# Linear attention: key blocks turned by TensorE in PSUM instead of by VectorE and a trip through DRAM

## The chip, the core and the metric

The kernel runs on one core of a Trainium2 chip. The metric is the device time of one execution in microseconds (us); lower is better. The engines are named as in the profile: PE is TensorE (PEld is its weight load, which overlaps it), DVE is VectorE, ACT is ScalarE, POOL is GpSimd, and SP is the engine whose queue starts most transfers. PSUM is the memory that PE writes to, SBUF the working memory. TensorE's clock has two levels, 1.2 and 2.4 GHz; the profile gives the granted clock as a share of the higher one.

## What is computed

Two transformer layers over x of shape (4, 1024, 256): softmax attention, a latent mixture of experts, a gated linear attention, and a mixture of experts with a capacity. The change lies in the third alone. Cut to what matters, the reference for one head (16 heads of width 128) is:

```python
qkv = silu(hidden @ w_qkv)                     # q, k, v
def step(kv, blk):                             # over blocks of the sequence
    qi, ki, vi = blk
    inter = (qi * q_decay) @ kv
    intra = ((qi @ ki.T) * diag_decay) @ vi
    kv = block_decay * kv + (ki * k_decay).T @ vi
    return kv, inter + intra
o = rmsnorm(o) * rms_weight * sigmoid(hidden @ w_gate)
out = o @ w_out
```

The kernel uses blocks of 128 positions. The update of `kv` sums over the positions of a block, so its key operand must have positions on the partitions. The scores want the width of the head there.

## The kernel before

`linear_attention_phase` ("lin" in the tile names) works on pairs of heads, `HP` = 8 pairs. For each pair it takes `TURNS` = 16 turns: the block c runs over 0 to 7 (`LAST` = 7), and the head j of the pair over 0 and 1. One turn handles one block of one head for all four sequences of the batch (`B4`), so most tiles are 128 x 512. The turns of a pair are written out; the pairs are a loop that each engine runs through by itself, and semaphores hold the engines together. No planner orders the work: each engine does what its function lists, in that order.

PE in a turn with c < `LAST` (112 of 128 turns) does, in order:

- `S`: four products of the key block `kT` and the query block `qT` (L2037). In f32 each leaves two records in the trace, so eight;
- the projections of query and key of the next turn into `PJ`, twelve matmuls of 512 columns (L1978);
- `O`: the masked scores `sd` on the values (L2054) and, from c = 1 on, the queries `qd` on the state `kv` (L2057);
- `KT`: four products of the decayed key rows `kd` and the values (L2064), the update of the state;
- the values' projection `VP` (L2009), the gate's projection (L1978), and the output product `OUT` (L2022).

Turns of the last block have no update of the state.

`kT` has the head's width on the partitions, while `kd` needs positions there. Before the change the turning is done in three steps. DVE transposes all 32 x 32 blocks of `kT` into `kblk` (`key_blocks`, L2127). SP writes `kblk` to the DRAM tensor `k_turned` (L1832), waits until it has landed, and reads it back with four transfers into `krow`, each block at its place (`key_rows`, L1835). DVE then multiplies `krow` by the decay into `kd` (L2153). This runs a turn ahead: the blocks of turn i + 1 are turned during turn i.

DVE's other work in a turn is `sd` (L2147), `go` (L2165), the state `kv` from `KT` (L2170 or L2173), `gol` (L2179) and the sum into `C_acc` (L2121). ACT applies the activations that bring `PJ`, `VP` and `O` out of PSUM. POOL makes `qd` (L1883) and sums squares (L1888). At the start of a pair DVE copies the decays to `dec` (L2143), for which the first `qd` and `sd` of the pair wait.

SP also loads the weights and decays of the next pair, in the middle of its key transfers, around the thirteenth turn of a pair.

`KT` is one PSUM bank. In the kernel before, only the update of the state writes it, and PE waits before that for the last reader, DVE's `kv` of the turn before (`dve_kv`, L2061).

Of the kernel before, what the change touches and what calls it, by code (L numbers as in the profile page):

```python
# [16 lines left out]
F32 = mybir.dt.float32  # L17
# [8 lines left out]
P = 128  # L26
# [1708 lines left out]
def linear_attention_phase(nc, X, XH, XL, ident, raw, wo_raw, dec_in, w_qkv, w_gate, w_out, rms_w, decays, kdec, bdec,  # L1735
# [9 lines left out]
    with Phase(nc, "lin") as ph:  # L1745
# [13 lines left out]
        qd = ph.sb("qd", [P, B4, BLK])  # L1759
        sd = ph.sb("sd", [P, B4, BLK])  # L1760
        kd = ph.sb("kd", [P, B4, DH])
        kblk = ph.sb("kblk", [P, 2, B4, BLK])
        krow = ph.sb("krow", [P, 2, B4, DH])
        turned = nc.dram_tensor("k_turned", (2, P, B4, BLK), F32, kind="Internal").ap()
        kv = ph.sb("kv", [P, 2, B4, DH])
        o2 = ph.sb("o2", [P, B4, BLK])
        go = ph.sb("go", [P, B4, BLK])
# [6 lines left out]
        OUT = ph.ps("OUT", [P, 2, 2, D])  # L1774
        VP = ph.ps("VP", [P, 2, 2 * DH])
        (w_in, wo_in, wo_scaled, woh_ready, act_goh, dve_gol, rms_in, dec_loaded, x_in, dec_ready, wh_ready, wl_ready, wo_ready, memsets, sum_set,
         pe_q, pe_k, pe_v, pe_g, pe_s, pe_o, pe_kv, pe_out0, pe_out1, pe_sum,
         act_q, act_k, act_v, act_g, act_sq, pool_qd, pool_sum,
         dve_sd, dve_kd, dve_kv, dve_go, dve_acc0, dve_acc1, mean_ready, root_ready) = ph.sems(
            "w_in wo_in wo_scaled woh_ready act_goh dve_gol rms_in dec_loaded x_in dec_ready wh_ready wl_ready wo_ready memsets sum_set "  # L1780
            "pe_q pe_k pe_v pe_g pe_s pe_o pe_kv pe_out0 pe_out1 pe_sum "
            "act_q act_k act_v act_g act_sq pool_qd pool_sum "
            "dve_sd dve_kd dve_kv dve_go dve_acc0 dve_acc1 mean_ready root_ready")
        pe_out = (pe_out0, pe_out1)
        dve_acc = (dve_acc0, dve_acc1)
        dve_kblk = ph.sem("dve_kblk")
        k_out = [ph.sem(f"k_out{j}") for j in range(2)]
        k_in = [ph.sem(f"k_in{j}") for j in range(2)]
        xh = XH[:].rearrange("p k (b c l) -> p k b c l", b=B4, c=NBLK)
        xl = XL[:].rearrange("p k (b c l) -> p k b c l", b=B4, c=NBLK)  # L1790
        acc_v = acc[:].rearrange("p (b c) n -> p b c n", b=B4)
# [4 lines left out]
        HP, TURNS = H // 2, 2 * NBLK  # L1796
        LAST = NBLK - 1
        STATES = 2 * LAST
        QUADS = P // 32
        block = ph.block()  # L1800

        def after(c, j):

            return (c, 1) if j == 0 else ((c + 1) % NBLK, 0)

        @block.sync
        def _(sp):
            sp.dma_start(rms[:], rms_w.rearrange("(h p) -> p h", p=P), allow_slow_non_contiguous=True).then_inc(rms_in, 16)

            def load_pair(g):  # L1810
                for w in range(3):
                    sp.dma_start(raw[:, w], wqkv_v[:, :, bass.ds(g * 2 * DH + w * HD, 2 * DH)]).then_inc(w_in, 16)
                sp.dma_start(raw[:, G], wg_v[:, :, bass.ds(g * 2 * DH, 2 * DH)]).then_inc(w_in, 16)
                sp.dma_start(wo_raw[:], w_out[bass.ds(g * 2 * DH, 2 * DH), :].rearrange("(j p) n -> p j n", p=P))\
                    .then_inc(wo_in, 16)

            def load_decays(g):
                sp.dma_start(dec_in[:], decays[bass.ds(g * 2, 2)].rearrange("j p w l -> p j w l")).then_inc(dec_loaded, 16)

            sp.dma_start(x_first, x_rows[0:RT * P, :].rearrange("(t p) n -> p t n", p=P)).then_inc(x_in, 16)  # L1820
            sp.sem_inc(w_in, 64)
            sp.sem_inc(wo_in, 16)
            sp.sem_inc(dec_loaded, 16)
            for j in range(2):
                sp.sem_inc(k_out[j], 16)
                sp.sem_inc(k_in[j], 16 * QUADS)

            def key_rows(g, c, j):

                n, m = g * STATES + 2 * c + j, g * LAST + c  # L1830
                sp.wait_ge(dve_kblk, n + 1)
                sp.dma_start(turned[j], kblk[:, j]).then_inc(k_out[j], 16)  # L1832
                sp.wait_ge(k_out[j], 16 * (m + 2))
                for q in range(QUADS):
                    sp.dma_start(krow[32 * q:32 * (q + 1), j].rearrange("t b (i d) -> t b i d", d=32),  # L1835
                                 turned[j, :, :, 32 * q:32 * (q + 1)].rearrange("(i t) b d -> t b i d", t=32))\
                        .then_inc(k_in[j], 16)

            key_rows(0, 0, 0)

            def head_pair(g, following):

                for c, j in itertools.product(range(NBLK), range(2)):
                    c1, j1 = after(c, j)
                    if (c, j) == (LAST, 1):
                        key_rows(g + 1, 0, 0)
                    elif c1 < LAST:
                        key_rows(g, c1, j1)
                    elif (c1, j1) == (LAST, 0):

                        sp.wait_ge(dec_ready, g + 1)
                        load_decays(following)
                        sp.wait_ge(wl_ready, 2 * (g + 1))
                        sp.wait_ge(wo_ready, 2 * (g + 1))
                        load_pair(following)

            with sp.Fori(0, HP - 1) as g:
                head_pair(g, g + 1)
            head_pair(HP - 1, 0)
            sp.wait_ge(w_in, 64 * (HP + 1))  # L1860
            sp.wait_ge(wo_in, 16 * (HP + 1))
            sp.wait_ge(dec_loaded, 16 * (HP + 1))
            sp.wait_ge(x_in, 16)
            sp.wait_ge(k_out[0], 16 * (HP * LAST + 2))
            sp.wait_ge(k_in[0], 16 * QUADS * (HP * LAST + 2))
            sp.wait_ge(k_out[1], 16 * (HP * LAST + 1))
            sp.wait_ge(k_in[1], 16 * QUADS * (HP * LAST + 1))

        @block.gpsimd
        def _(pool):  # L1870
# [98 lines left out]

        @block.tensor  # L1970
        def _(pe):
            give_credit(pe, pe_q, pe_k, pe_v, pe_g, pe_s, pe_o, pe_kv, pe_out0, pe_out1)

            def project(bank, w, c, j, sem):
                n = 0
# [54 lines left out]
            with pe.Fori(0, HP) as g:  # L2030
                for c, j in itertools.product(range(NBLK), range(2)):
# [6 lines left out]
                    ins.then_inc(pe_s, 1)  # L2038

                    if c < LAST:  # L2040
                        project_qk(i + 1, c + j, 1 - j, g)
                    elif j == 0:
                        project_q(i + 1, c, 1, g)
                        pe.wait_ge(dve_kv, g * STATES + 2 * c - 1)
                    else:
                        output(i - 1, g, 0)
                        pe.wait_ge(dve_kv, g * STATES + 2 * c)
# [9 lines left out]
                            ins = nc.tensor.matmul(O[:, b, :], kv[:, j, b, :], qd[:, b, :], start=False, stop=True)  # L2057
                    ins.then_inc(pe_o, 1)
                    if c < LAST:
                        if (c, j) != (0, 0):  # L2060
                            pe.wait_ge(dve_kv, g * STATES + 2 * c + j)  # L2061
                        pe.wait_ge(dve_kd, done(g * STATES + 2 * c + j))
                        for b in range(B4):
                            ins = nc.tensor.matmul(KT[:, b, :], kd[:, b, :], v[:, c % 2, b, j * DH:(j + 1) * DH],  # L2064
                                                   start=True, stop=True)
                        ins.then_inc(pe_kv, 1)
                        project_v(g * TURNS + 2 * (c + 1) + j, c + 1, j, g)
                        project_g(i + 1, c + j, 1 - j)
                        output(i, g, j)
                    elif j == 0:  # L2070

                        project_k(i + 1, c, 1)
                        project_g(i + 1, c, 1)
                    else:

                        project_qk(i + 1, 0, 0, g + 1)
                        project_v(i + 1, 0, 0, g + 1)
                        output(i, g, j)
                        project_g(i + 1, 0, 0)
                        project_v(i + 2, 0, 1, g + 1)  # L2080
# [12 lines left out]
        def _(dve):  # L2093
# [26 lines left out]
                    dst = acc_v[:, 2 * half:2 * half + 2, c, :]  # L2120
                    nc.vector.tensor_tensor(dst, OUT[:, half], dst, ALU.add).then_inc(dve_acc[half], 1)  # L2121

            def key_blocks(i, g, c, j):

                dve.wait_ge(k_out[j], 16 * (g * LAST + c + 1))
                dve.wait_ge(act_k, done(i))
                nc.vector.transpose(kblk[:, j].rearrange("p b l -> p (b l)"), kT[:, j].rearrange("p b l -> p (b l)"))\  # L2127
                    .then_inc(dve_kblk, 1)

            weights_low(0, 0)  # L2130
            weights_low(0, 1)
            weights_out(0, (slice(0, 1), slice(1, 2)))
            key_blocks(0, 0, 0, 0)
            dve.wait_ge(memsets, 2)
            with dve.Fori(0, HP) as g:
                for c, j in itertools.product(range(NBLK), range(2)):
# [10 lines left out]
                    nc.vector.tensor_tensor(sd[:], S[:], dec[:, j, 1:2, :].to_broadcast([P, B4, BLK]),  # L2147
                                            ALU.mult).then_inc(dve_sd, 1)
                    if c < LAST:
                        dve.wait_ge(k_in[j], 16 * QUADS * (g * LAST + c + 2))  # L2150
                        if (c, j) != (0, 0):
                            dve.wait_ge(pe_kv, done(g * STATES + 2 * c + j - 1))
                        nc.vector.tensor_scalar(kd[:], krow[:, j], kdec[:, bass.ds(h, 1)], None, ALU.mult)\  # L2153
                            .then_inc(dve_kd, 1)
                    c1, j1 = after(c, j)
                    if c1 < LAST and (c, j) != (LAST, 1):
                        key_blocks(i + 1, g, c1, j1)
                    if (c, j) == (LAST, 1):
                        weights_low(g + 1, 0)
                        weights_low(g + 1, 1)  # L2160
# [16 lines left out]
                    dve.wait_ge(act_goh, done(i))  # L2177
                    dve.wait_ge(pe_out1, done(i - 1))
                    nc.vector.tensor_tensor(gol[:], go[:], goh[:].bitcast(F32), ALU.subtract).then_inc(dve_gol, 1)  # L2179
                    if (c, j) == (LAST, 1):  # L2180
                        key_blocks(i + 1, g + 1, 0, 0)
                    if (c, j) != (LAST, 0):
                        add_output(i, c)
                    if (c, j) == (LAST, 1):
# [750 lines left out]
```

## Time and profile before

| | |
|---|---|
| median of 3 runs | 2885.12 us (2883.79 to 2887.01) |
| the profiled execution's own time | 2887.01 us |
| its span, first to last instruction | 2885.3 us |
| PE busy | 2644.5 us (92%) |
| DVE busy | 1707.9 us (59%) |
| mean granted clock | 0.942 |
| the linear attention's turns | 1240.9 to 2580 us, 128 turns |
| DMA in that stage | 23% of 16 engines' time |

The profiled execution is the slowest of the three runs, 1.9 us over their median. A busy PE means that matmuls overlap in its pipeline; how fast it goes is read from the distance between starts, not from the duration of one.

### The profile page before, as it was taken

How to read it: one execution, taken by the hardware profiler on the slowest of the kernel's cores; microseconds unless marked ns; L12 is line 12 of the kernel's file. 1: busy time of each engine (PE TensorE's matmuls, PEld its weight loads, DVE VectorE, ACT ScalarE, POOL GpSimd, SP SyncE). 2: the span in 40 equal slices, each digit the busy share in tenths (PEclk: the TensorE clock that was granted, in tenths of full speed). 3: DMA queues.
4: the chain of work that ended last, by engine and by line, in shares of the span. 5: the costliest groups of instructions: out<-in, count | busy, mean ns of one | idle time of the engine just before them, and what ended most of it. 6: DMA issues, size and time to landing. Idle time of an engine off the chain costs nothing. (4 is left out here: it accounts for less than half of the span.)

```text
span 2885.3 us, 50333 instructions
## 1 busy us (share of the span) xinstructions
PE 2644.5 (92%) x17194; PEld 2126.3 (74%) x17194; DVE 1707.9 (59%) x3298; ACT 1413.5 (49%) x2605; POOL 792.8 (27%) x803
## 2 busy tenths in 40 slices
PE   7899999979979999699999999999999999995574
PEld 6444444458758888589898998999999998984452
DVE  6688888626678888654555445454554545548321
ACT  6377777756558877633333333333333333337310
POOL 3521212100052222132222222222222222223574
PEclk9799999989989999799999999999999999986665
DMA  8964646030055544322222222222222222224476
GB/s 250 211 107 65 87 64 88 4 100 3 4 213 185 189 187 176 110 59 52 60 52 57 52 62 49 50 59 52 60 52 59 53 50 60 51 57 156 109 172 124
DMA packets 413585, 263.19 MB, mean 91 GB/s; under 512 B 257952, under 2 KB 375616, under 8 KB 404608
## 3 DMA queue, kind: packets, MB, share of 16 engines
q1 hardware_dynamic: 405104, 245.69, 33.6%
q0 software_dynamic: 8256, 14.52, 2.9%
q8 instruction: 139, 2.28, 0.3%
q14 instruction: 86, 0.70, 0.1%
HBM read 183.93 MB, written 80.40 MB: 92 GB/s over the span
## 5 line engine op out<-in xcount | busy, mean ns | idle before, releaser
L1888 POOL TENSOR_TENSOR lin_o2sum<-lin_o2sum,lin_o 128x512 f32<-128x512 f32 x128 | 185.4, 1448 | 930.6 <-ACT lin_o L1931 930.6
L875 DVE TENSOR_REDUCE score_pm<-score_SM 128x1 f32<-128x512 f32 (+3 forms) x608 | 364.2, 655 | 80.4 <-PE score_SM L735 47.6
L829 ACT ACTIVATE score_PR<-score_SE 128x512 f32<-128x512 f32 (+1 forms) x640 | 309.7, 558 | 106.1 <-PE score_SE L763 102.5
L2121 DVE TENSOR_TENSOR C_acc<-lin_OUT,C_acc 128x512 f32<-128x512 f32 x256 | 176.2, 691 | 244.5 <-PE lin_OUT L2022 242.9
L1978 PE MATMUL lin_PJ<-C_XH,lin_WH 128*128 128x512 f32 x774 | 254.3, 410 | 8.4 <-DVE lin_WL L2101 8.4
L1908 ACT ACTIVATE lin_qT<-lin_PJ 128x512 f32<-128x512 f32 x129 | 77.0, 597 | 377.6 <-PE lin_PJ L1978 370.5
L735 PE MATMUL score_SM<-A_KR,A_QR 96*128 96x512 bf16 (+3 forms) x768 | 228.8, 339 | 13.5 <-DVEq L81 10.1
L1978 PE MATMUL lin_PJ<-C_XL,lin_WH 128*128 128x512 f32 x774 | 241.0, 392 | 0.0
L1978 PE MATMUL lin_PJ<-C_XH,lin_WL 128*128 128x512 f32 x774 | 240.2, 392 | 0.0
L763 PE MATMUL score_SE<-A_QR,A_KR 99*128 99x512 bf16 (+3 forms) x768 | 210.5, 330 | 2.0 <-ACT score_PR L829 1.5
L1936 ACT ACTIVATE lin_goh<-lin_go 128x512 fp32r<-128x512 f32 x128 | 81.0, 633 | 250.9 <-DVE lin_go L2165 250.9
L2127 DVE STREAM_TRANSPOSE lin_kblk<-lin_kT 128x512 f32<-128x512 f32 x113 | 80.4, 711 | 201.4 <-ACT lin_kT L1912 201.4
L1636 ACT ACTIVATE experts_h<-experts_z 128x512 f32<-128x512 f32 x256 | 161.1, 629 | 70.5 <-DVE experts_z L1541 67.1
L2054 PE MATMUL lin_O<-lin_sd,lin_v 128*128 128x128 f32 x1024 | 190.4, 275 | 3.7 <-POOL lin_qd L1883 3.7
L1541 DVE SCALAR_TENSOR_TENSOR experts_z<-experts_HP,experts_sq 128x512 f32<-128x512 f32 x256 | 173.9, 685 | 17.6 <-PE experts_HP L1673 14.4
L1883 POOL TENSOR_TENSOR lin_qd<-lin_qT,lin_dec 128x512 f32<-128x512 f32 x128 | 166.0, 1297 | 60.8 <-DVE lin_dec L2143 60.8
L2057 PE MATMUL lin_O<-lin_qd,lin_kv 128*128 128x128 f32 x896 | 173.2, 275 | 0.0
L2054 PEld LDWEIGHTS lin_O<-lin_sd,lin_v 128*128 128x128 f32 x1024 | 159.9, 191 | 15.9 <-issue 6.7
L702 POOL TENSOR_SCALAR_AFFINE_SELECT score_PR<-score_PR 128x512 f32<-128x512 f32 x128 | 79.7, 635 | 333.6 <-ACT score_PR L829 333.6
L1978 PEld LDWEIGHTS lin_PJ<-C_XL,lin_WH 128*128 128x128 f32 x774 | 145.9, 189 | 33.4
L1978 PEld LDWEIGHTS lin_PJ<-C_XH,lin_WL 128*128 128x128 f32 x774 | 145.9, 189 | 32.3
L1548 DVE TENSOR_TENSOR experts_hl<-experts_h,experts_hh 128x512 fp32r<-128x512 f32 x192 | 139.8, 728 | 33.9 <-ACT experts_hh L1637 25.5
(354 smaller groups left out, 6515.0 us busy)
## 6 DMA issues: line engine op xcount, KB each, us to landing
experts_sq<-B_roots SPq DMA_DIRECT2D x64, 1024.0 KB, 4.7
k_turned<-lin_kblk SPq DMA_DIRECT2D x113, 256.0 KB, 2.0
lin_krow<-k_turned SPq DMA_DIRECT2D x452, 64.0 KB, 2.4
A_QR<-q_parts SPq DMA_DIRECT2D x96, 128.0 KB, 6.5
A_KR<-k_parts SPq DMA_DIRECT2D x96, 128.0 KB, 6.8
kept_GU<-L_ffn_gate_up_proj SPq DMA_DIRECT2D x48, 192.0 KB, 3.0
v_rows<-inp_vt SPq DMA_DIRECT2D x32, 256.0 KB, 4.1
A_V<-v_rows SPq DMA_DIRECT2D x16, 512.0 KB, 10.8
```

Of the source, the lines that this page charges most:

```text
L735: ins = nc.tensor.matmul(SM[:, count % RING, at:at + nk], QR[0:ROWS_QK, u, h0 + j, t * P:(t + 1) * P], KR[0:ROWS_QK, u, h0 + j, k0:k0 + nk ...
L763: ins = nc.tensor.matmul(SE[:, e % RING, at:at + nq], KR[0:ROWS_ALL, u, h, kt * P:(kt + 1) * P], QR[0:ROWS_ALL, u, h, q:q + nq], start=Tru ...
L829: nc.scalar.activation(PR[:, st % BUFS, h, 0:width], SE[:, e % RING, 0:width], ACT.Exp, scale=SCALE)\
L875: nc.vector.tensor_reduce(pm[:, n % 2, h0:h0 + nh, t, k0 // CHUNK], SM[:, count % RING, 0:nh * nk].rearrange("p (h k) -> p h k", h=nh), AX ...
L1541: nc.vector.scalar_tensor_tensor(z[:, e % 2], HP[:, e % BUFS], 0.0, sq[:, (e // QE) % BUFS, e % QE], ALU.max, ALU.mult).then_inc(dve_z, 1)
L1636: nc.scalar.activation(h[:, e % BUFS], z[:, e % 2], ACT.Square).then_inc(act_h, 1)
L1883: nc.gpsimd.tensor_tensor(qd[:], qT[:, j], dec[:, j, 0:1, :].to_broadcast([P, B4, BLK]), ALU.mult).then_inc(pool_qd, 1)
L1888: nc.gpsimd.tensor_tensor(o2sum[:, c], o2sum[:, c], o2[:], ALU.add).then_inc(pool_sum, 1)
L1978: ins = nc.tensor.matmul(PJ[:, bank], a[:, w, k, j * DH:(j + 1) * DH], x[:, k, :, c, :], start=(n == 0), stop=(n == 3 * KD - 1))
L2054: ins = nc.tensor.matmul(O[:, b, :], v[:, c % 2, b, j * DH:(j + 1) * DH], sd[:, b, :], start=True, stop=(c == 0))
L2057: ins = nc.tensor.matmul(O[:, b, :], kv[:, j, b, :], qd[:, b, :], start=False, stop=True)
L2121: nc.vector.tensor_tensor(dst, OUT[:, half], dst, ALU.add).then_inc(dve_acc[half], 1)
```

## The change

The transposition moves to PE. After the four products of `S`, PE transposes the four 128 x 128 blocks of `kT` into `KT`, and DVE multiplies them by the decay straight from PSUM into `kd`. The state's product then overwrites the same bank. The wait for the last reader of `KT` moves ahead of the transposes. `key_blocks`, `key_rows`, the tiles `kblk` and `krow`, the DRAM tensor `k_turned` and their semaphores are gone; SP's loads for the next pair are now issued as soon as their waits allow.

```diff
-        kblk = ph.sb("kblk", [P, 2, B4, BLK])
-        krow = ph.sb("krow", [P, 2, B4, DH])
-        turned = nc.dram_tensor("k_turned", (2, P, B4, BLK), F32, kind="Internal").ap()
...
-            def key_rows(g, c, j):
-
-                n, m = g * STATES + 2 * c + j, g * LAST + c
-                sp.wait_ge(dve_kblk, n + 1)
-                sp.dma_start(turned[j], kblk[:, j]).then_inc(k_out[j], 16)
-                sp.wait_ge(k_out[j], 16 * (m + 2))
-                for q in range(QUADS):
-                    sp.dma_start(krow[32 * q:32 * (q + 1), j].rearrange("t b (i d) -> t b i d", d=32),
-                                 turned[j, :, :, 32 * q:32 * (q + 1)].rearrange("(i t) b d -> t b i d", t=32))\
-                        .then_inc(k_in[j], 16)
...
             with sp.Fori(0, HP - 1) as g:
-                head_pair(g, g + 1)
-            head_pair(HP - 1, 0)
+
+                sp.wait_ge(dec_ready, g + 1)
+                load_decays(g + 1)
+                sp.wait_ge(wl_ready, 2 * (g + 1))
+                sp.wait_ge(wo_ready, 2 * (g + 1))
+                load_pair(g + 1)
+
+            sp.wait_ge(wl_ready, 2 * HP)
+            sp.wait_ge(wo_ready, 2 * HP)
+            load_pair(0)
...
                     ins.then_inc(pe_s, 1)
 
                     if c < LAST:
+                        if (c, j) != (0, 0):
+                            pe.wait_ge(dve_kv, g * STATES + 2 * c + j)
+                        for b in range(B4):
+                            ins = nc.tensor.transpose(KT[:, b, :], kT[:, j, b, :], ident[:])
+                        ins.then_inc(pe_kt, 1)
                         project_qk(i + 1, c + j, 1 - j, g)
...
                     if c < LAST:
-                        if (c, j) != (0, 0):
-                            pe.wait_ge(dve_kv, g * STATES + 2 * c + j)
                         pe.wait_ge(dve_kd, done(g * STATES + 2 * c + j))
...
-            def key_blocks(i, g, c, j):
-
-                dve.wait_ge(k_out[j], 16 * (g * LAST + c + 1))
-                dve.wait_ge(act_k, done(i))
-                nc.vector.transpose(kblk[:, j].rearrange("p b l -> p (b l)"), kT[:, j].rearrange("p b l -> p (b l)"))\
-                    .then_inc(dve_kblk, 1)
...
                     if c < LAST:
-                        dve.wait_ge(k_in[j], 16 * QUADS * (g * LAST + c + 2))
+                        dve.wait_ge(pe_kt, done(g * STATES + 2 * c + j))
                         if (c, j) != (0, 0):
                             dve.wait_ge(pe_kv, done(g * STATES + 2 * c + j - 1))
-                        nc.vector.tensor_scalar(kd[:], krow[:, j], kdec[:, bass.ds(h, 1)], None, ALU.mult)\
+                        nc.vector.tensor_scalar(kd[:], KT[:], kdec[:, bass.ds(h, 1)], None, ALU.mult)\
                             .then_inc(dve_kd, 1)
-                    c1, j1 = after(c, j)
-                    if c1 < LAST and (c, j) != (LAST, 1):
-                        key_blocks(i + 1, g, c1, j1)
```

## Rows read from the trace of the kernel before

**Rows 1.** The page: busy time by engine, and the granted clock in 40 slices.

```profile
PE 2644.5 (92%) x17194; PEld 2126.3 (74%) x17194; DVE 1707.9 (59%) x3298; ACT 1413.5 (49%) x2605; POOL 792.8 (27%) x803
...
PEclk9799999989989999799999999999999999986665
```

**Rows 2.** Windows of single turns: stretch, length, busy, clock, DMA share, GB/s.

```profile
1897.08:1911.54 14.46, 12.91 (x91) 11.78 (x90) 10.12 (x16) 6.49 (x10) 4.17 (x3) 1.00 0.11 29
...
1576.14:1586.59 10.45, 9.99 (x67) 8.92 (x68) 5.08 (x8) 3.52 (x6) 3.96 (x3) 1.00 0.17 43
...
1921.30:1930.94 9.64, 9.64 (x68) 8.90 (x67) 5.14 (x9) 3.51 (x6) 2.55 (x2) 1.00 0.27 59
1930.94:1941.47 10.53, 10.53 (x76) 9.79 (x75) 5.31 (x9) 3.51 (x6) 2.85 (x2) 1.00 0.28 60
...
2046.81:2057.34 10.53, 10.53 (x76) 9.79 (x75) 4.51 (x8) 3.51 (x6) 2.67 (x2) 1.00 0.51 157
```

**Rows 3.** Timeline of PE, one whole turn: start, time, line, operation.

```profile
1941.47 1.05 PE L2037 MATMUL lin_S<-lin_qT,lin_kT 128*128 128x128 f32 x8
1942.28 0.71 PE L1978 MATMUL lin_PJ<-C_XH,lin_WH 128*128 128x512 f32 x2
...
1945.11 0.38 PE L2054 MATMUL lin_O<-lin_sd,lin_v 128*128 128x128 f32 x2
...
1946.89 1.06 PE L2064 MATMUL lin_KT<-lin_v,lin_kd 128*128 128x128 f32 x8
1947.70 0.48 PE L2009 MATMUL lin_VP<-lin_WH,C_XH 128*128 128x256 f32 x2
...
1949.21 0.63 PE L1978 MATMUL lin_PJ<-C_XH,lin_WH 128*128 128x512 f32 x2
...
1950.60 0.28 PE L2022 MATMUL lin_OUT<-lin_WOH,lin_goh 128*128 128x256 f32 x1
...
1952.01 0.38 PE L2037 MATMUL lin_S<-lin_qT,lin_kT 128*128 128x128 f32 x2
```

**Rows 4.** Timeline of DVE in the same turn, in brackets the idle time before.

```profile
1942.56 0.69 DVE L2147 TENSOR_TENSOR lin_sd<-lin_S,lin_dec 128x512 f32<-128x512 f32 x1 [0.20 <-PE lin_S L2037]
1943.17 0.48 DVE L2153 TENSOR_SCALAR lin_kd<-lin_krow,kdec 128x512 f32<-128x512 f32 x1
1945.93 0.71 DVE L2127 STREAM_TRANSPOSE lin_kblk<-lin_kT 128x512 f32<-128x512 f32 x1 [2.28 <-ACT lin_kT L1912]
...
1948.17 0.75 DVE L2173 SCALAR_TENSOR_TENSOR lin_kv<-lin_kv,bdec,lin_KT 128x512 f32<-128x512 f32 x1 [0.39 <-PE lin_KT L2064]
```

**Rows 5.** Timelines of PE around f32 transposes in three other stages.

```profile
511.35 0.60 PE L792 MATMUL score_TR<-ident,score_OS 128*128 128x128 f32 x4
511.79 0.38 PE L763 MATMUL score_SE<-A_QR,A_KR 99*128 99x512 bf16 x1
...
652.43 1.03 PE L1072 MATMUL front_TR<-ident,front_lines 128*128 128x128 f32 x8
653.22 0.72 PE L1097 MATMUL front_HP<-front_XH,front_WH 128*128 128x512 f32 x2
...
1210.39 1.97 PE L169 MATMUL lnC_tr<-ident,lnC_rows 128*128 128x128 f32 x8 [2.62 <-ACT lnC_rows L193]
```

**Rows 6.** Windows: around a run of transposes, and the row-making stage (columns as above).

```profile
510.50:512.60 2.10, 2.10 (x17) 1.10 (x19) 1.93 (x4) 1.42 (x3) 0.00 (x0) 1.00 0.03 12
...
1210.00:1214.00 4.00, 2.71 (x12) 2.32 (x13) 2.71 (x13) 4.00 (x8) 0.00 (x0) 0.50 0.00 0
```

**Rows 7.** Waits, 1228 to 2580 us: total, times, longest.

```profile
DVE lin_kd L2153 <- DMA lin_krow<-k_turned: 28.1, 36, 3.1
...
PE lin_S L2037 <- issue: 8.0, 7, 1.9
...
PE lin_O L2054 <- POOL lin_qd L1883: 3.7, 12, 0.5
...
PE lin_KT L2064 <- DVE lin_kd L2153: 0.7, 1, 0.7
```

More of the change, by code:

```diff
@@ L1776, in linear_attention_phase @@
         (w_in, wo_in, wo_scaled, woh_ready, act_goh, dve_gol, rms_in, dec_loaded, x_in, dec_ready, wh_ready, wl_ready, wo_ready, memsets, sum_set,
-         pe_q, pe_k, pe_v, pe_g, pe_s, pe_o, pe_kv, pe_out0, pe_out1, pe_sum,
+         pe_q, pe_k, pe_v, pe_g, pe_s, pe_kt, pe_o, pe_kv, pe_out0, pe_out1, pe_sum,
          act_q, act_k, act_v, act_g, act_sq, pool_qd, pool_sum,
@@ L1780, in linear_attention_phase @@
             "w_in wo_in wo_scaled woh_ready act_goh dve_gol rms_in dec_loaded x_in dec_ready wh_ready wl_ready wo_ready memsets sum_set "
-            "pe_q pe_k pe_v pe_g pe_s pe_o pe_kv pe_out0 pe_out1 pe_sum "
+            "pe_q pe_k pe_v pe_g pe_s pe_kt pe_o pe_kv pe_out0 pe_out1 pe_sum "
             "act_q act_k act_v act_g act_sq pool_qd pool_sum "
@@ L1785, in linear_attention_phase @@
         dve_acc = (dve_acc0, dve_acc1)
-        dve_kblk = ph.sem("dve_kblk")
-        k_out = [ph.sem(f"k_out{j}") for j in range(2)]
-        k_in = [ph.sem(f"k_in{j}") for j in range(2)]
         xh = XH[:].rearrange("p k (b c l) -> p k b c l", b=B4, c=NBLK)
@@ L1798, in linear_attention_phase @@
         STATES = 2 * LAST
-        QUADS = P // 32
         block = ph.block()
-        def after(c, j):
-            return (c, 1) if j == 0 else ((c + 1) % NBLK, 0)
         @block.sync
@@ L1823, in _ @@
             sp.sem_inc(dec_loaded, 16)
-            for j in range(2):
-                sp.sem_inc(k_out[j], 16)
-                sp.sem_inc(k_in[j], 16 * QUADS)
-            def key_rows(g, c, j):
-                n, m = g * STATES + 2 * c + j, g * LAST + c
-                sp.wait_ge(dve_kblk, n + 1)
-                sp.dma_start(turned[j], kblk[:, j]).then_inc(k_out[j], 16)
-                sp.wait_ge(k_out[j], 16 * (m + 2))
-                for q in range(QUADS):
-                    sp.dma_start(krow[32 * q:32 * (q + 1), j].rearrange("t b (i d) -> t b i d", d=32),
-                                 turned[j, :, :, 32 * q:32 * (q + 1)].rearrange("(i t) b d -> t b i d", t=32))\
-                        .then_inc(k_in[j], 16)
-            key_rows(0, 0, 0)
-            def head_pair(g, following):
-                for c, j in itertools.product(range(NBLK), range(2)):
-                    c1, j1 = after(c, j)
[L1845 to L1855, printed above, removed]
-            with sp.Fori(0, HP - 1) as g:
-                head_pair(g, g + 1)
-            head_pair(HP - 1, 0)
+            with sp.Fori(0, HP - 1) as g:
+                sp.wait_ge(dec_ready, g + 1)
[6 more added lines that the diff above has]
+            load_pair(0)
             sp.wait_ge(w_in, 64 * (HP + 1))
             sp.wait_ge(wo_in, 16 * (HP + 1))
-            sp.wait_ge(dec_loaded, 16 * (HP + 1))
             sp.wait_ge(x_in, 16)
[L1864 to L1867, printed above, removed]
         @block.gpsimd
@@ L1971, in _ @@
         def _(pe):
-            give_credit(pe, pe_q, pe_k, pe_v, pe_g, pe_s, pe_o, pe_kv, pe_out0, pe_out1)
+            give_credit(pe, pe_q, pe_k, pe_v, pe_g, pe_s, pe_kt, pe_o, pe_kv, pe_out0, pe_out1)
             def project(bank, w, c, j, sem):
@@ L2132, in _ @@
             weights_out(0, (slice(0, 1), slice(1, 2)))
-            key_blocks(0, 0, 0, 0)
             dve.wait_ge(memsets, 2)
@@ L2149, in _ @@
                     if c < LAST:
-                        dve.wait_ge(k_in[j], 16 * QUADS * (g * LAST + c + 2))
+                        dve.wait_ge(pe_kt, done(g * STATES + 2 * c + j))
                         if (c, j) != (0, 0):
                             dve.wait_ge(pe_kv, done(g * STATES + 2 * c + j - 1))
-                        nc.vector.tensor_scalar(kd[:], krow[:, j], kdec[:, bass.ds(h, 1)], None, ALU.mult)\
+                        nc.vector.tensor_scalar(kd[:], KT[:], kdec[:, bass.ds(h, 1)], None, ALU.mult)\
                             .then_inc(dve_kd, 1)
-                    c1, j1 = after(c, j)
-                    if c1 < LAST and (c, j) != (LAST, 1):
-                        key_blocks(i + 1, g, c1, j1)
                     if (c, j) == (LAST, 1):
@@ L2179, in _ @@
                     nc.vector.tensor_tensor(gol[:], go[:], goh[:].bitcast(F32), ALU.subtract).then_inc(dve_gol, 1)
-                    if (c, j) == (LAST, 1):
-                        key_blocks(i + 1, g + 1, 0, 0)
                     if (c, j) != (LAST, 0):
```

## The prediction, made before the changed kernel was run

> **What bounds the kernel now.** I read the page first. PE is busy for 92% of the span, DVE for 59%, and the granted clock is high in the slices of the linear attention [rows 1]. The chain that ended last lies in the final stage and says nothing of this one, so I cut this stage into its turns, by windows from one first product of `S` to the next. A steady turn takes 10.53 us and PE is busy for all of it; so is a turn in which DMA moves twice as much (share 0.51 against 0.28, the same 10.53) [rows 2]. The first block's second turn takes 9.64 and is full as well. The reader is to see that a turn's length does not follow the DMA share or DVE's busy time (4.51 to 5.31 us of 10.53); it is PE's program.
>
> The timeline of PE shows that there are no holes inside. The differences between starts are 0.81 us for `S`, 2.83 for the projections of query and key, 1.78 for `O`, 0.81 for `KT`, 1.51 for the values, 1.39 for the gate and 1.41 for the output: 10.54 us together [rows 3]. Whatever is put into PE's order here is paid in full, and whatever is taken from other engines is paid back only where PE waited for them.
>
> Where did it wait? The waits of the stage are few. PE waited for `kd`, the product of the path that is removed, once, for 0.7 us, though DVE itself waited for the key rows 36 times, 28.1 us in all [rows 7]. PE waited for `qd` 12 times, 3.7 us in all, and 7 times for nothing visible ("issue"), 8.0 us in all, ahead of the first `S` of a pair, where the loop goes back [rows 7]. The turn before such a start takes 14.46 us with 12.91 busy, and a first turn with a wait in it takes 10.45 with 9.99 busy [rows 2]. So of some 1,340 us PE has about 12 to give.
>
> **What is removed.** (a) DVE's block transpose, 0.71 us in each turn [rows 4]. DVE idled 2.28 us before it, and it delayed nobody on PE's path: worth nothing to the time. (b) One write and four reads of SP for each of the 112 turns. They are late for `kd`, but PE only felt it once: worth 0.7 us, in the first turn of the stage, where the key rows came back late. (c) Their load on the DMA engines, 23% of the stage. The equal turns at 0.28 and 0.51 say that PE's pace does not feel it. At the seams between pairs, though, whose turn has a DMA share of 0.11 [rows 2], the reads for the next pair's first turn fall near the point where PE's loop goes back, and that is where the 8.0 us of issue lie; if fetching instructions is what PE waits for, less traffic could shorten it. Bounds: nothing, and 8.0 us. I take 1 us, close to nothing, since the waits are there whether a pair's seam is quiet or not.
>
> **What is added on PE.** Four transposes in each of 14 x 8 = 112 turns, 448 in all. The stage has none; others do. Four f32 transposes of 128 x 128 moved the start of the next matmul by 511.79 - 511.35 = 0.44 us, eight by 653.22 - 652.43 = 0.79 us [rows 5]. The two agree: the last record before a change to the single-pass kind starts its successor early. The stage shows the same discount: the 16 records of `O` take 1.78 (0.111 each) because f32 work follows, while the 8 of `KT` and of `S` take 0.81 and not 0.89, because such a change follows [rows 3]. With the discount of 0.08 added back, eight transposes take 0.87, 0.109 each. In the new order `S` is followed by f32 work and loses its discount, and the transposes get it: net four full transposes, 4 x 0.11 = 0.44 us per turn. Bounds: 0.395 (half of the 0.79) and 0.54 (0.44 and 0.1 more, if a change between the two kinds costs about one record's slot each turn). I take 0.44, the row of four. Were a transpose priced like a true f32 product, it would be 0.89 (half of the 1.78 for eight products); each leaves one record, not two, so I hold that unlikely. No gain is possible here: PE works in order and each record takes its slot.
>
> 112 x 0.44 = 49.3 us. Bounds: 112 x 0.395 = 44.2 and 112 x 0.54 = 60.5.
>
> The duration of one transpose, 0.27 us (0.60 for a run of four with starts 0.11 apart), are not the price, since starts lie 0.11 apart at the high clock. The Trainium skill ("TensorE: Matmul & The Clock Gate", Part 4) gives about 275 ns for a transpose inside a kernel; by that figure 448 would be an estimated 123 us. The trace has the same duration but shows that they overlap.
>
> **What hides a part of it.** In first turns of a pair where `O` waits for `qd` (four of the eight, the wait up to 0.5 us), the transposes lie between `S` and `O` and fill the wait: 4 x 0.44 = 1.8 us come back. In the steady turns nothing is hidden.
>
> **What moves.** The wait for `dve_kv` goes from before `KT` to before the transposes, some 5 us earlier in PE's order, and all of PE's work queues behind it. In the turn shown `kv` ends at 1948.17 + 0.75 = 1948.92, and the next transposes would start after `S`, at 1952.82. It is 3.9 us early. Cost nothing; if that cover were gone, PE would stall by the rest each turn.
>
> `kd` now waits for the transposes instead of the key rows. They end about 1.3 us after `S` starts, just when DVE does `sd` (1942.56 to 1943.25), so `kd` follows as before. Reading PSUM it takes up to the 0.75 us of `kv`, the nearest row with that source, instead of 0.48 [rows 4]. That gives 1944.0 against a need at 1946.89 + 0.44: over 3 us of cover, at no cost. On DVE the balance is -0.71 + 0.27 per turn. What queues behind `kd` there is `go`, which starts at `O`'s end, long after.
>
> The delayed projections: query and key of the next turn come 0.44 us later after `S`, but the whole turn is 0.44 us longer, so their distance to their user stays. SP's loads for the next pair now start in its first turn instead of its thirteenth. They fill tiles that are free by then, and are needed ten turns later: nothing. The last decay load is dropped: nothing.
>
> **Sum.** 49.3 - 1.8 (waits filled) - 0.7 (the one late `kd`) - 1 (seams) = +45.8 us, 1.6%. The profiled execution took 2887.0 us (span 2885.3 and 1.7 around it), which gives 2932.8. The median of the three runs lies 1.9 below the profiled one, so I forecast 2931 for a median.
>
> **Rivals.**
> *A transpose costs more than its slot* (a seam in each turn, or the price of true f32 products): 0.54 to 0.89 us per turn, 60 to 100 us, less the same 3.5 given back: 2942 to 2981. For it: S, KT and O show that order matters at the level of 0.1 us. Against: two runs in other stages agree on 0.11. Chance 0.08.
>
> *A new stall on PE through the single `KT` bank.* The bank is now written twice and read twice in a turn, one after the other, so PE waits for DVE in two places. From the cover of over 3 us in both, DVE would have to be 3 us late before it counts; each 0.5 us beyond is 56 us, so about 2987. Nothing in DVE's timeline is near that. Chance 0.03.
>
> *The clock falls.* The stage's granted clock is 1.00 in every turn [rows 2], and 1.00 around a run of transposes among matmuls as well; it is 0.50 in the stage that has only short runs of transposes between idle times [rows 6], where eight take 1.97 us to run through against 1.03 [rows 5]. Were it to fall during transposes alone, they would cost twice 0.44: +95 us, 2980. The Trainium skill (same page, Part 4) says that transposes do not count as busy for the clock gate. By that rule 0.44 us of each turn would be idle time to it; the window with four transposes at 1.00 speaks against a loss from that. Chance 0.02.
>
> *The other side: PE was slowed by the traffic it gets rid of, and the change is not slower.* The key transfers touch SBUF throughout the stage. If they stretched PE's weight loads, the turns would shrink once they are gone; from 0.44 us per turn on (10.53 becoming 10.09 without the transposes) it decides, and gives 2885 or less. Against it: equal turns at shares of 0.28 and 0.51. The seams alone, all 8.0 us, cannot do it. Chance 0.04, with 0.02 of it within 0.2% (6 us, about what a measurement of this kernel can tell from no change).
>
> *Smaller than forecast, through the seams*: all 8.0 us of issue and the waits for `qd` go, with the low price of a transpose: 44.2 - 8.0 - 3.7 - 0.7 = +31.8, 2917. Chance of landing from there to 2922: 0.05.
>
> **Numbers.** The forecast, 2922 to 2942, has 0.78. Its low end is the low price (44.2) less the waits filled, the late `kd` and half of the seams (1.8, 0.7, 4.0): +37.7, 2923. Its high end is the high price less the waits filled and the late `kd`: +58, rounded down to 2942. The rivals in their order have 0.08, 0.03, 0.02, 0.04 and 0.05. They leave 0.22 outside; widening the range to 2920 and 2945 takes in the near edges of the first and the last, so no more than 0.2 is left out. Slower by over 0.2%: 0.78 + 0.08 + 0.03 + 0.02 + 0.05 = 0.96; within 0.2%: 0.02; faster: 0.02.
>
> **What the changed profile would show.** Steady turns of 10.97 us (first block 10.08) and turns of the last block unchanged; `KT<-ident,kT` x448 with starts 0.11 apart; no wait of PE ahead of them, nor for `kd`; `kd` at about 0.7 us from PSUM; DVE busy about 50 us less; DMA share of the stage down from 0.23 to a few hundredths; clock still 1.00. The forecast is wrong if a turn grows by clearly other than 0.44, if PE shows a wait on `kv`, or if the last-block turns shrink, which would mean that traffic mattered.

## The result, and the profile after

The changed kernel takes 2929.3 us (median of 4 runs, 2929.02 to 2931.56) against 2884.7 us before (4 runs). The ratio is 1.0155, with a 95% interval of 1.0141 to 1.0170: 44.6 us slower, where +45.8 and a median of 2931 had been forecast.

The page of the changed kernel, in the order of [rows 1]; below the clock's line is that of the DMA share:

```profile
PE 2694.3 (92%) x17642; PEld 2176.9 (74%) x17642; DVE 1654.2 (56%) x3185; ACT 1414.2 (48%) x2605; POOL 795.0 (27%) x803
...
PEclk9799999999999999699999999999999999996666
DMA  8955555030065454300000000000000000004476
```

PE has 448 more records and is busy 49.8 us longer. DVE is busy 53.7 us less, and the DMA share in the stage falls from 0.23 to 0.04. Of the busy times PE's alone grew clearly, and the time grew with it.

Windows of the changed kernel: a seam (the last turn of a pair up to the first `S` of the next), a first turn, the turn behind it, and a steady turn. They answer to [rows 2].

```profile
1916.61:1930.90 14.29, 12.93 (x92) 11.78 (x90) 9.84 (x16) 6.49 (x10) 4.49 (x4) 1.00 0.01 2
1930.90:1941.09 10.19, 10.19 (x70) 9.43 (x71) 3.83 (x6) 3.52 (x6) 3.63 (x3) 1.00 0.52 158
1941.09:1951.19 10.10, 10.10 (x73) 9.34 (x72) 4.72 (x8) 3.51 (x6) 2.62 (x2) 1.00 0.00 0
1951.19:1962.17 10.98, 10.98 (x80) 10.22 (x79) 4.76 (x8) 3.51 (x6) 2.85 (x2) 1.00 0.01 1
```

A steady turn went from 10.53 to 10.98 us, the turn behind the first from 9.64 to 10.10. The clock is 1.00 in these windows and in every other of the stage's turns. The loads for the next pair now make a share of 0.52 in the first turn, which is nevertheless full.

The steady turn on PE, to be laid beside [rows 3]:

```profile
1951.19 1.05 PE L1996 MATMUL lin_S<-lin_qT,lin_kT 128*128 128x128 f32 x8
1952.08 0.60 PE L2003 MATMUL lin_KT<-ident,lin_kT 128*128 128x128 f32 x4
1952.43 0.71 PE L1937 MATMUL lin_PJ<-C_XH,lin_WH 128*128 128x512 f32 x2
1952.98 0.62 PE L1937 MATMUL lin_PJ<-C_XL,lin_WH 128*128 128x512 f32 x2
1953.45 0.62 PE L1937 MATMUL lin_PJ<-C_XH,lin_WL 128*128 128x512 f32 x2
...
1955.27 0.38 PE L2018 MATMUL lin_O<-lin_sd,lin_v 128*128 128x128 f32 x2
...
1957.06 1.06 PE L2026 MATMUL lin_KT<-lin_v,lin_kd 128*128 128x128 f32 x8
1957.87 0.48 PE L1968 MATMUL lin_VP<-lin_WH,C_XH 128*128 128x256 f32 x2
```

`S` now occupies 0.89 us where it had 0.81, the four transposes 0.35, and the projections 2.84 for 2.83. From `O` on all distances are the old ones to a hundredth. The 0.45 us of a turn are thus 0.08 more for `S`, 0.35 in the transposes' own place, and 0.02 of small differences behind them. The early start of the projections is no gain: their first pair takes 0.55 us to the next start, the second 0.47.

The same turn on DVE, to be laid beside [rows 4]:

```profile
1952.28 0.69 DVE L2101 TENSOR_TENSOR lin_sd<-lin_S,lin_dec 128x512 f32<-128x512 f32 x1 [0.20 <-PE lin_S L1996]
1952.89 0.74 DVE L2107 TENSOR_SCALAR lin_kd<-lin_KT,kdec 128x512 f32<-128x512 f32 x1
1957.26 0.69 DVE L2116 SCALAR_TENSOR_TENSOR lin_go<-lin_gT,lin_O 128x512 f32<-128x512 f32 x1 [3.63 <-PE lin_O L2021]
1958.34 0.75 DVE L2124 SCALAR_TENSOR_TENSOR lin_kv<-lin_kv,bdec,lin_KT 128x512 f32<-128x512 f32 x1 [0.39 <-PE lin_KT L2026]
```

`kd` follows `sd` without a hole, takes 0.74 us from PSUM, and is done at 1953.63, 3.4 us ahead of the product at 1957.06. Behind it DVE idles 3.63 us ahead of `go`, where the block transpose used to stand.

The waits of the stage in the changed kernel, against [rows 7]:

```profile
PE lin_S L1996 <- issue: 6.5, 7, 1.1
...
PE lin_O L2018 <- POOL lin_qd L1842: 2.4, 8, 0.3
DVE lin_dec L2097 <- issue: 1.7, 7, 0.3
```

In the kernel before, DVE's wait ahead of the copy of the decays (`dec`) was twelve times as long:

```profile
DVE lin_dec L2143 <- issue: 20.9, 7, 3.4
```

The waits of PE and of DVE for the key chain are gone. There is no wait of PE ahead of the transposes, nor for `kd`. The eight waits for `qd` that are left stand in the last turn of each pair, and stood there before: of the twelve in [rows 7], only four (1.4 us) were in first turns.

Where the 44.0 us between the two spans (2929.3 and 2885.3) lie can be read from the starts of `S`. The 104 turns with transposes that are not a pair's first grew by 0.453 us each, 47.1 in all. The eight first turns together went from 81.3 to 81.5 (+0.2 instead of 3.6). The seven seams went from 100.5 to 99.1 (-1.4). The other turns of the last block stayed at 6.83. That is +46.0 from the first `S` to the last. The first `S` came 2.3 us earlier, at 1238.62 for 1240.91, and the part behind the last one is 0.3 longer.

### The profile page after: what moved, and what is told of

Read it like the earlier page. It is cut to its first block and busy times, and to the rows that moved or that the text cites. A ratio compares the mean times of both kernels' runs of the same rounds, so it can differ in the third digit from the quotient of the medians.

```text
span 2929.3 us, 50261 instructions
## 1 busy us (share of the span) xinstructions
PE 2694.3 (92%) x17642; PEld 2176.9 (74%) x17642; DVE 1654.2 (56%) x3185; ACT 1414.2 (48%) x2605; POOL 795.0 (27%) x803
## 5 line engine op out<-in xcount | busy, mean ns | idle before, releaser
L875 DVE TENSOR_REDUCE score_pm<-score_SM 128x1 f32<-128x512 f32 (+3 forms) x608 | 364.5, 657 | 81.6 <-PE score_SM L735 48.8
L2116 DVE SCALAR_TENSOR_TENSOR lin_go<-lin_gT,lin_O 128x512 f32<-128x512 f32 x128 | 88.1, 689 | 412.6 <-PE lin_O L2021 368.0
```

The costliest lines, as they stand in the source:

```text
L875: nc.vector.tensor_reduce(pm[:, n % 2, h0:h0 + nh, t, k0 // CHUNK], SM[:, count % RING, 0:nh * nk].rearrange("p (h k) -> p h k", h=nh), AX ...
```

## Experiments

The theory to be tested: PE's program is full, so each transpose costs its slot, and nothing that is taken from DVE or from the DMA engines comes back outside the few waits of the seams and first turns. The main rival: the traffic had slowed PE, and the change pays more for the transposes than it seems and gets a part back. Each kernel was compared with the kernel before on the same chip (medians there 2884.1).

**Removal alone.**

```diff
-                        for b in range(B4):
-                            ins = nc.tensor.transpose(KT[:, b, :], kT[:, j, b, :], ident[:])
-                        ins.then_inc(pe_kt, 1)
...
-                        dve.wait_ge(pe_kt, done(g * STATES + 2 * c + j))
...
-                        nc.vector.tensor_scalar(kd[:], KT[:], kdec[:, bass.ds(h, 1)], None, ALU.mult)\
+                        nc.vector.tensor_scalar(kd[:], kT[:, j], kdec[:, bass.ds(h, 1)], None, ALU.mult)\
```

> The changed kernel without its transposes; kd is kT times the decay, straight from SBUF, so the keys stay unturned and the states and the output are not those of the reference. It is the removal alone: no block transposes on DVE, no key transfers, no transposes on PE. Theory (PE's order is full, traffic and DVE's work cost it nothing outside the seams): steady turns of 10.53 us as before, the late first kd gone, seams about 1.4 us shorter in all, some waits for lin_qd back; in all 2879 to 2884 us. Rival (the traffic slowed PE, and a transpose costs more than its slot of 0.11 us, the two partly cancelling): steady turns clearly under 10.53, from 10.1 on, and 2840 us or less.

Measured: 2885.63 us (10 runs), ratio to before 1.0003 (0.9993 to 1.0012). Two windows of this kernel, a steady turn and one first turn, and its waits:

```profile
1929.61:1940.15 10.54, 10.54 (x77) 9.80 (x76) 4.51 (x8) 3.51 (x6) 2.85 (x2) 1.00 0.01 2
...
1740.93:1752.29 11.36, 11.36 (x66) 10.38 (x67) 3.57 (x6) 3.52 (x6) 2.94 (x3) 0.85 0.45 141
```

```profile
PE lin_S L1996 <- issue: 10.6, 7, 1.9
...
PE lin_O L2015 <- POOL lin_qd L1842: 2.4, 8, 0.3
...
DVE lin_dec L2094 <- issue: 1.7, 7, 0.3
```

The steady turn is that of before to a hundredth (the 96 turns from the second block to the seventh add up to 1011.2 us in both), without the key traffic and without DVE's block transposes. The rival's 10.1 is out: the removal is worth nothing to a steady turn. The total, though, is 1.6 us above the upper end of my 2879 to 2884. The seams did not get shorter but took 103.2 us (issue ahead of `S` 10.6 us, the most of any kernel here), and one first turn lost 1.6 us to a granted clock of 0.85. The other seven first turns took 9.66 to 9.76 us. I had expected some waits for `qd` to be back. None is back in first turns, although no transpose stands in their place; the eight that are listed are those of the last turns of the pairs, as in the changed kernel.

**Addition alone.**

```diff
                     if c < LAST:
+                        if (c, j) != (0, 0):
+                            pe.wait_ge(dve_kv, g * STATES + 2 * c + j)
+                        for b in range(B4):
+                            nc.tensor.transpose(KT[:, b, :], kT[:, j, b, :], ident[:])
                         project_qk(i + 1, c + j, 1 - j, g)
...
-                        if (c, j) != (0, 0):
-                            pe.wait_ge(dve_kv, g * STATES + 2 * c + j)
```

> The kernel before with the four transposes added to PE's order at the place of the change; nobody reads them, kd still comes from the key rows. It is the addition alone, with the traffic kept. Theory: steady turns of 10.98 us, first-turn waits filled, the late first kd and the seams as before: 2885 + 51 - 2 = 2934 us, 3 to 5 us above the changed kernel. Rival (traffic slows PE): turns over 11.2 and 2955 us or more.

Measured: 2933.27 us, ratio 1.0168 (1.0151 to 1.0185). Its steady turn:

```profile
1951.01:1962.00 10.99, 10.99 (x81) 10.23 (x80) 5.32 (x9) 3.51 (x6) 2.85 (x2) 1.00 0.26 56
```

The share is 0.26 with the traffic and the turn as long as in the changed kernel without it. In a steady turn the addition is the whole change. Its first turns take 83.3 us for 81.5: 1.0 of that is the first turn of the stage, which still waits for the key rows. Its seams take 99.1 us, exactly what the changed kernel takes, with the traffic there.

**DVE's block transposes put back, no traffic.** The edit adds again the tile, the semaphore and the function that the change removed, without the waits for the transfers. Cut to the function and its calls in the loop:

```diff
+            def key_blocks(i, n, j):
+
+                if not isinstance(i, int):
+                    dve.wait_ge(dve_kblk, n)
+                dve.wait_ge(act_k, done(i))
+                nc.vector.transpose(kblk[:, j].rearrange("p b l -> p (b l)"), kT[:, j].rearrange("p b l -> p (b l)"))\
+                    .then_inc(dve_kblk, 1)
...
+                    c1, j1 = after(c, j)
+                    if c1 < LAST and (c, j) != (LAST, 1):
+                        key_blocks(i + 1, g * STATES + 2 * c1 + j1, j1)
...
+                    if (c, j) == (LAST, 1):
+                        key_blocks(i + 1, (g + 1) * STATES, 0)
```

> The changed kernel with DVE's block transposes put back into kblk at their old places, which nobody reads; no transfers. Theory: DVE has 0.7 us per turn to spare, the total is that of the changed kernel within 1 us, 2929. It also separates two reasons for the seams: DVE's idle time ahead of lin_dec (issue) was 20.9 us before and 1.7 after. If it was the traffic beside the going back of the loop, it stays under 3 us here; if it was the length of DVE's loop body, it comes back to 15 us or more. I expect the traffic to be the reason, 0.6 to 0.4.

Measured: 2929.85 us, ratio 1.0155 (1.0138 to 1.0172), the time of the changed kernel. So the block transposes cost nothing, as expected. My lean on DVE's idle time ahead of `dec` was wrong. The waits of this kernel:

```profile
DVE lin_dec L2112 <- issue: 19.4, 7, 2.9
...
PE lin_S L2002 <- issue: 6.3, 7, 1.1
...
PE lin_O L2024 <- POOL lin_qd L1848: 2.3, 8, 0.3
```

DVE idles 19.4 us ahead of `dec` again, with no key traffic at all, so what stands in its loop body sets that, not the traffic. The instruction packets go with it. Two of the DMA queues of the stage (packets, MB, share), first in this kernel:

```profile
q8 instruction: 94, 1.54, 0.5%
q14 instruction: 41, 0.34, 0.1%
```

and then the changed one:

```profile
q8 instruction: 94, 1.54, 0.5%
q14 instruction: 5, 0.04, 0.0%
```

Queue 14 carries 41 instruction packets where the block transposes are in the loop, and 5 where they are not. All this changed the total by nothing: the first turns add up to 81.6 us for 81.5.

**The transposes placed late.**

```diff
-                        if (c, j) != (0, 0):
-                            pe.wait_ge(dve_kv, g * STATES + 2 * c + j)
-                        for b in range(B4):
-                            ins = nc.tensor.transpose(KT[:, b, :], kT[:, j, b, :], ident[:])
-                        ins.then_inc(pe_kt, 1)
                         project_qk(i + 1, c + j, 1 - j, g)
...
                     ins.then_inc(pe_o, 1)
                     if c < LAST:
+                        if (c, j) != (0, 0):
+                            pe.wait_ge(dve_kv, g * STATES + 2 * c + j)
+                        for b in range(B4):
+                            ins = nc.tensor.transpose(KT[:, b, :], kT[:, j, b, :], ident[:])
+                        ins.then_inc(pe_kt, 1)
                         pe.wait_ge(dve_kd, done(g * STATES + 2 * c + j))
```

> The changed kernel with the four transposes moved behind O, directly ahead of the state's product, so that transposes, kd and the product follow one another with nothing in between on PE. Theory (it is the place that keeps the chain off PE's path): a stall of about 1.1 us before each of 112 products (0.27 for the last transpose to end, 0.2 to reach DVE, 0.69 for kd, 0.05 back, less the 0.11 of a slot), turns of 12.1 us, about 3053 us. Rival (PE has other work queued that hides it, or DVE's queue adds more): 2930, or over 3100 us.

Measured: 3059.24 us, ratio 1.0603 (1.0584 to 1.0621), with steady turns of 12.12 us. PE and then DVE in one of them:

```profile
2024.61 0.60 PE L2022 MATMUL lin_KT<-ident,lin_kT 128*128 128x128 f32 x4
2026.06 1.16 PE L2026 MATMUL lin_KT<-lin_v,lin_kd 128*128 128x128 f32 x8 [0.84 <-DVE lin_kd L2107]
```

```profile
2025.25 0.75 DVE L2107 TENSOR_SCALAR lin_kd<-lin_KT,kdec 128x512 f32<-128x512 f32 x1 [4.27 <-PE lin_KT L2022]
```

The four transposes and the stall take 1.45 us of PE's order, and the whole turn is 1.59 us longer than before; the same four transposes cost 0.45 when the projections and `O` stand behind them. The steady turn is as forecast. The total is 6 us above the 3053: the steady turns lose 1.13 us against the changed kernel, and those of the first block 1.3 to 1.4. The chain of `KT`, `kd` and `KT` is thus real. Its place in the change hides it.

**Price by number and place.** Three kernels: every transpose twice, one transpose instead of four, and the four between the projections and `O`.

```diff
-                        for b in range(B4):
+                        for b in (*range(B4), *range(B4)):
```

> The changed kernel with every transpose issued twice, eight per turn into the same bank. Theory (a transpose is a slot of 0.11 us in PE's order, wherever it stands, and nothing hides it): steady turns of 10.99 + 0.44 = 11.43 us, in all 2929 + 112 x 0.44 = 2979 us. Rival (the first transposes pay a change of kind, later ones are nearly free, or they start to stall on the bank): turns of 11.1 or less, or over 11.6. For the seams between pairs I have no price; their sum was 99.1 us with this traffic and this body of PE's loop, 103.2 without any transposes, so I expect it to move with PE's code and give 96 to 104.

```diff
-                        for b in range(B4):
-                            ins = nc.tensor.transpose(KT[:, b, :], kT[:, j, b, :], ident[:])
+                        ins = nc.tensor.transpose(KT[:, 0, :], kT[:, j, 0, :], ident[:])
...
-                        nc.vector.tensor_scalar(kd[:], KT[:], kdec[:, bass.ds(h, 1)], None, ALU.mult)\
+                        nc.vector.tensor_scalar(kd[:], KT[:, 0:1, :].to_broadcast([P, B4, DH]), kdec[:, bass.ds(h, 1)], None, ALU.mult)\
```

> The changed kernel with one transpose per turn instead of four; kd takes all four of its parts from the first, so three quarters of the keys are left unturned and the output is not the reference's. Theory (price in proportion to the number): steady turns of 10.65 us, 0.114 over 10.53, in all 2892 to 2899 us. Rival (most of the 0.45 us is a fixed price for changing kind and back): turns of 10.8 or more, 2913 us or more.

Measured: eight transposes 2980.82 us (ratio 1.0336, 1.0319 to 1.0354), one transpose 2891.94 us (ratio 1.0030, 1.0018 to 1.0041). A steady turn with eight:

```profile
1975.35:1986.79 11.44, 11.44 (x85) 10.67 (x84) 4.87 (x8) 3.51 (x6) 2.85 (x2) 1.00 0.01 1
```

and one with one:

```profile
1930.78:1941.42 10.64, 10.64 (x78) 9.90 (x77) 4.77 (x8) 3.51 (x6) 2.85 (x2) 1.00 0.01 2
```

With 0, 1, 4 and 8 transposes a steady turn takes 10.53, 10.64, 10.98 and 11.44 us: 0.11 each, from the first on. There is no fixed price for a run of them, and no transpose is free. The total with one lies at the lower edge of the 2892 to 2899 forecast, as its first turns show no wait either: seven of the eight take 9.86 to 9.88, 0.11 over the 9.75 with none.

```diff
-                        if (c, j) != (0, 0):
-                            pe.wait_ge(dve_kv, g * STATES + 2 * c + j)
-                        for b in range(B4):
-                            ins = nc.tensor.transpose(KT[:, b, :], kT[:, j, b, :], ident[:])
-                        ins.then_inc(pe_kt, 1)
                         project_qk(i + 1, c + j, 1 - j, g)
+                        if (c, j) != (0, 0):
+                            pe.wait_ge(dve_kv, g * STATES + 2 * c + j)
+                        for b in range(B4):
+                            ins = nc.tensor.transpose(KT[:, b, :], kT[:, j, b, :], ident[:])
+                        ins.then_inc(pe_kt, 1)
```

> The changed kernel with the transposes between the projections of query and key and the products of O, so that S keeps its early successor and f32 work follows the transposes. Theory (four full slots, either way): steady turns of 10.98 us, kd ready about 0.6 us ahead of the state's product, in all 2929 to 2931 us. Rival (the price depends on the neighbours by a slot of 0.1 us per turn): turns of 10.88 or 11.08, 11 us less or more.

Measured: 2934.04 us (2933.05 to 2937.58), ratio 1.0178 (1.0161 to 1.0195). A turn of the first block and a steady one:

```profile
1944.06:1954.49 10.43, 10.35 (x72) 9.37 (x71) 4.80 (x8) 3.51 (x6) 2.96 (x2) 1.00 0.00 0
1954.49:1965.46 10.97, 10.97 (x80) 10.18 (x79) 4.86 (x8) 3.51 (x6) 2.85 (x2) 1.00 0.01 1
```

The steady turn is as forecast, so the place does not matter to the price. The total missed my 2929 to 2931 by 3 us. In the first block `O` has half its products (0.89 us for 1.78). There the cover of 0.6 us that I had worked out for a steady turn is gone, and PE loses about 0.34 us to the wait for `kd` in each of 16 turns: 10.43 for 10.10, 5.4 us in all.

**The kernel before, profiled again,** with no edit.

> The kernel before, unchanged, profiled a second time, to see how far the seams of one program differ from execution to execution. If the seams belong to the code, the sum of the seven seam turns is 100.5 us again within 0.5, and the sum of the eight first turns 81.3 within 0.3; if they are chance, it differs by 1 us or more, and the differences between kernels (98.7 to 103.2) say little.

Measured: a single time of 2883.35 us. The seams add up to 99.5 us (100.5 the first time) and the first turns to 82.6 (81.3). Steady turns are the same. Both limits that I had set for "belongs to the code" (0.5 and 0.3) are passed, so seams and first turns differ by about 1 us from execution to execution. The first `S` came at 1237.56, 3.4 us earlier than in the other profile. The queue whose packets went with DVE's loop body above, in this profile:

```profile
q14 instruction: 43, 0.35, 0.1%
```

## Why the prediction was right, and where it was not

**What bounds the stage.** Right, and shown from both sides: removal alone leaves a steady turn at 10.54, addition alone gives 10.99, against 10.53 [rows 2]. The two turns of equal length with different traffic had pointed to it. In the steady turns the traffic had cost PE nothing.

**The price of the transposes.** Forecast 0.44 us per turn and 49.3 us; the measured 0.453 makes 50.8. The accounting was right in its result: `S` lost its discount of 0.08 and the transposes have it [rows 3]. The reason given was too wide: ahead of the bf16 matmul the four transposes of [rows 5] took their full 0.44, though that matmul too leaves one record, so a change of kind alone does not bring the discount. The distances between starts were the price, not the duration of 0.27 us. The runs with one, four and eight transposes show 0.11 each. The Trainium skill ("TensorE: Matmul & The Clock Gate", Part 4) gives about 275 ns for one transpose inside a kernel, in bf16. The trace has 273 ns as its duration, but the price was less than half of that.

**DVE, `kd` and the `KT` bank.** Right: 0.74 us from PSUM, 3.4 us of cover, no wait in either place. The run with the transposes placed late shows what lies under the cover: 1.1 us per steady turn more, and 130 us in all.

**The clock.** Right for this change: 1.00 in all turns of the changed kernel's stage.

**The waits that come back.** Forecast 1.8 and 0.7 us. The eight first turns gave back 3.4 us against the first profile of before (3.6 due, 0.2 found), and 4.7 against the second. The term was too small. An unhindered first turn of the kernel before takes 9.76 us, as this window of one shows:

```profile
1911.54:1921.30 9.76, 9.76 (x66) 9.00 (x67) 4.68 (x8) 3.51 (x6) 3.87 (x3) 1.00 0.23 53
```

Four others were 0.45 to 0.70 us longer, 2.4 us in all, more than the four waits of PE seen in them (1.4 us). I had taken back only the 0.44 per turn that transposes can fill. The mechanism of this step failed too. The waits were not filled by the transposes, they were gone without them: with the removal alone, and with one transpose, first turns have none. DVE, whose `dec` is no longer late (issue time from 20.9 to 1.7 us), is the likely reason, but not shown to be it: no run has a late `dec` with neither the traffic nor the transposes. Where `dec` is late and transposes are there, they do cover the waits: with the block transposes put back the first turns add up to 81.6, and with the traffic as well to 82.3 once the late `kd` is taken off, which is within the 1 us of chance. The late `kd` is worth 1.0 rather than 0.7, as the run with the addition alone shows.

**The seams.** This step failed in its reason. I took 1 us off because the key reads might delay the fetching of PE's instructions. The seams did get 1.4 us shorter than in the first profile of before, but only 0.4 shorter than in the second. They are as short with the traffic and the transposes (99.1), and longest with neither (103.2), though with one transpose and no traffic they take 99.3. Less traffic did not shorten them. All these sums differ by PE's issue time ahead of `S` alone; without it the seams take 92.4 to 92.6 us in each of these kernels. What makes the issue time 6.3 us in one kernel and 10.6 in another remains open: chance within about 1 us is shown, and the 103.2 lies outside of it. It was profiled once.

**The sum.** +45.8 forecast, +44.0 between the profiled spans, +44.6 between the medians. Several small misses add up to -1.8, and partly cancel: +1.5 for the transposes, -0.9 for the waits in the first turns and the late `kd` together, -0.4 for the seams, and -2.0 that lies outside the stage and is within what the second profile of before shows as chance (3.4 us in the place of the first `S`).

That the total came out so close is in part luck: the price of the transposes was right by its working, but the seams' term had a wrong reason, and the waits' term the wrong size and mechanism.

No version tried beats the kernel before. The removal alone, which leaves the keys unturned and so stands for a free way of turning them, ties with it at a ratio of 1.0003.

## What to carry to other kernels

Before moving work onto an engine, cut its stage into periods and ask whether a period changes when other engines' load does; if it does not, everything added there is paid in full, and the relief elsewhere is worth only the waits that you can name. Price an added pipelined instruction by the distance between starts next to neighbours of the same kind. Check a cover in the thinnest turn of the loop, not in the steady one: here half of `O` was missing in the first block.

## What the runs showed of the hardware

An f32 transpose of 128 x 128 on PE takes one slot of 0.11 us among other work at a granted clock of 1.00, at both places tried without a stall. The projections behind f32 work start about 0.08 us early (0.81 for 0.89 us behind eight records, 0.35 for 0.44 behind four transposes), and their first pair then takes 0.55 us where the next takes 0.47. Ahead of a bf16 matmul four transposes took the full 0.44 [rows 5].

What stands in an engine's loop body can set what each return costs: with fourteen block transposes and their waits in the body, DVE idled 2.8 to 3.2 us per return, with 41 to 43 instruction packets on queue 14; without them it idled 0.2 us, with 5. No run tried the length of the body apart from its content. The Trainium skill ("Runtime: NRT & Kernel Launch", Instruction fetch mechanics) says that a taken branch to a target outside the instructions held makes the engine wait for a fetch. The packets and the idle time agree with that.

In one first turn of the kernel with the removal alone the granted clock was 0.85, after a seam in which PE had idled 1.8 us ("issue"), and the turn took 11.36 us instead of 9.75. None of the other turns of that kernel did this, though two of them followed seams with as much idle time (1.8 and 1.9 us), and what decided it is open.
